# Geometry rows gathered by written-out transfers straight into their home, without row buffers and copies

## The edit

The geo stage is written out on GpSimd instead of looped: each of the 196 indirect transfers writes its 128 rows to `kept_g` directly, and takes its row numbers from `edge_s` without the copy into the window `win`. It waits for `base_out` ahead of the first one, and for the group four before it to have landed. SyncE's 49 copies, GpSimd's waits for them and the window copies go. Layer 1's consumers wait for the transfers instead of the copies.

```diff
-        rows_in = Slots(S, "rows_in", {"x0": (2 * GC, OC // GC), "l0": (GC, NG), "geo": (GC, NG), "l1": (2 * GC, NG),
+        rows_in = Slots(S, "rows_in", {"x0": (2 * GC, OC // GC), "l0": (GC, NG), "l1": (2 * GC, NG),
                                        "l2": (GC, NG), "l3": (GC, NG)})
...
-        rows_out = Slots(S, "rows_out", {"l0": (GC, NG), "l3": (GC, NG)})
+        rows_moved = Slots(S, "rows_moved", {"geo": (GC, NG), "l0": (GC, NG), "l3": (GC, NG)})
...
             steps(sp, [(flags("l0", flag_row(cont_d[0]), "l0_scanned"), 0),
-                       (keep("geo", lambda g: kept_g[:, chunks(g), :], lambda s: row[:, s, :, 0:GW]), 0), (results0, 9)])
+                       (results0, 9)])
...
             all_kept("l0")
             pool.wait_ge(S("l0_turned"), NG)
-            steps(pool, [(fetch("geo", [(res_g, edge_s[:, 1, :], 0)], []), 0)], unroll=2 * UNROLL)
-            all_kept("geo")
             for b in range(2):
                 pool.wait_ge(S(f"base_out{b}"), 32 * BASE_USES[b])
+            for g in range(NG):
+                s, k = g % FEW, g // FEW
+                if k:
+                    pool.wait_ge(rows_moved.sem(s), rows_moved.after("geo", s, k))
+                for c in range(g * GC, g * GC + GC):
+                    pool.indirect_dma_start(kept_g[:, c, :], None, res_g, bass.IndirectOffsetOnAxis(edge_s[:, 1, c:c + 1], 0))\
+                        .then_inc(rows_moved.sem(s), 16)
             results_out("l0")
...
             for s in range(FEW):
-                act.wait_ge(rows_kept.sem(s), rows_kept.end("geo", s))
+                act.wait_ge(rows_moved.sem(s), rows_moved.end("geo", s))
...
             for s in range(FEW):
-                dve.wait_ge(rows_kept.sem(s), rows_kept.end("geo", s))
+                dve.wait_ge(rows_moved.sem(s), rows_moved.end("geo", s))
```

More of the change, by code:

```diff
@@ L254, in build @@
         S = Sems(nc, ctx, "s")
-        rows_in = Slots(S, "rows_in", {"x0": (2 * GC, OC // GC), "l0": (GC, NG), "geo": (GC, NG), "l1": (2 * GC, NG),
+        rows_in = Slots(S, "rows_in", {"x0": (2 * GC, OC // GC), "l0": (GC, NG), "l1": (2 * GC, NG),
                                        "l2": (GC, NG), "l3": (GC, NG)})
-        rows_kept = Slots(S, "rows_kept", {"x0": (1, OC // GC), "l0": (3, NG), "geo": (1, NG), "l1": (1, NG), "l2": (1, NG),
+        rows_kept = Slots(S, "rows_kept", {"x0": (1, OC // GC), "l0": (3, NG), "l1": (1, NG), "l2": (1, NG),
                                          "put": (1, NG)})
-        rows_out = Slots(S, "rows_out", {"l0": (GC, NG), "l3": (GC, NG)})
+        rows_moved = Slots(S, "rows_moved", {"geo": (GC, NG), "l0": (GC, NG), "l3": (GC, NG)})
         rows_res = Slots(S, "rows_res", {"l0": (1, NG), "l1": (1, NG), "l2": (1, NG)})
@@ L540, in put_rows @@
             def put_rows(g, s, k):
-                sp.wait_ge(rows_out.sem(s), rows_out.after("l0", s, k)) if not (isinstance(k, int) and k == 0) else None
+                sp.wait_ge(rows_moved.sem(s), rows_moved.after("l0", s, k)) if not (isinstance(k, int) and k == 0) else None
                 sp.dma_start(row[:, s, :, 0:F], by_src[:, chunks(g), 3 * F:4 * F]).then_inc(rows_kept.sem(s), 16)
@@ L571, in window @@
                 hold(S(name), k + 1 + phase * WINDOWS)
-            phases = ("x0", "l0", "geo", "l1", "l2", "l3")
+            phases = ("x0", "l0", "l1", "l2", "l3")
             layers = ("l0", "l3")
@@ L599, in load @@
                         hold(S(name), g - FEW + 1)
-                    if tag in ("l0", "geo", "l1", "l2"):
+                    if tag in ("l0", "l1", "l2"):
                         hold(rows_kept.sem(s), rows_kept.after(tag, s, k))
@@ L623, in store @@
                         pool.indirect_dma_start(out, bass.IndirectOffsetOnAxis(win_p[:, turn, s, c:c + 1], 0),
-                                                of(s, c), None, bounds_check=N - 1, oob_is_err=False).then_inc(rows_out.sem(s), 16)
+                                                of(s, c), None, bounds_check=N - 1, oob_is_err=False).then_inc(rows_moved.sem(s), 16)
                 return store
@@ L628, in settled @@
                 for s in range(FEW):
-                    pool.wait_ge(rows_out.sem(s), rows_out.end(tag, s))
+                    pool.wait_ge(rows_moved.sem(s), rows_moved.end(tag, s))
             pool.wait_ge(S("src_in"), 48)
@@ L1160, in f @@
                     if tag == "l3":
-                        act.wait_ge(rows_out.sem(s), rows_out.after(tag, s, k))
+                        act.wait_ge(rows_moved.sem(s), rows_moved.after(tag, s, k))
                     for c in range(GC):
```

## What the kernel has to compute

```python
edge_index = jnp.stack([src, dst])
x = _layernorm(x + _L0_gnn_ref(x, edge_index, w, fc_w, fc_b, bias))          # attention over edges, 4 heads
x = _layernorm(x + _L1_gnn_ref(x, edge_weight, edge_attr_3, edge_index, ...)) # message from R(distance), Y(direction)
x = _layernorm(x + _L2_gnn_ref(x, edge_index, Wq, Wk, Wv, Wout))             # attention, 4 heads
x = _layernorm(x + _L3_gnn_ref(x, edge_attr_3, edge_index, W, b))            # 16 harmonics of direction x features, @ W
...
# in layer 1:
Y = spherical_harmonics(rel_vec)
Fj = features[src]
acc = acc + _NORM[i] * jnp.einsum('euv,ef,evi,ofi->euo', Rb[..., k], Yf, Fb, C)
out = out.at[dst].add(msg)
# in layer 3:
msg = node_features[sources][:, :, None] * Y[:, None, :]
agg = jax.ops.segment_sum(msg, targets, num_segments=n_atoms)
```

## Where the time went without the edit

| what | before |
|---|---|
| median of 3 runs | 2968.0 us |
| profiled execution, its time and its span | 2965.76 us, 2963.4 us |
| busy: TensorE, VectorE, ScalarE, GpSimd | 1701.7, 2095.7, 521.3, 2078.7 us |
| geo gathers `row<-res_g` (196): first and last start | 845.0, 1150.9 us |
| copies `kept_g<-row` (49): first and last issue | 867.3, 1153.6 us |
| layer 0's scan: first start | 919.9 us |
| layer 0's result stores (49): last issue | 1180.3 us |
| window copy ahead of layer 1's gathers: end | 1183.8 us |

### Profiler output for the unedited kernel

How to read it: one execution, slowest core, us unless ns; L and a number is a source line. 1 busy time by engine, 2 the same in 40 slices (tenths; PEclk the granted TensorE clock), 3 DMA queues, 4 the chain that set the end, 5 groups by cost and what they waited for, 6 DMA issues and landing times.

```text
span 2963.4 us, 35391 instructions
## 1 busy us (share of the span) xinstructions
PE 1701.7 (57%) x7305; PEld 1320.1 (45%) x7305; DVE 2095.7 (71%) x4139; ACT 521.3 (18%) x1857; POOL 2078.7 (70%) x2256
## 2 busy tenths in 40 slices
PE   0001101054425896689899985554599567777774
PEld 0000000044423554577777764443255356766663
DVE  7599978998787887699999995555653355555552
ACT  0001000133322221122222221000243301111111
POOL 7777777577764774777777764776577746677775
PEclk9999996555556656555555555555665578788876
DMA  8712221466641433111111111222122200000000
GB/s 63 77 38 60 43 63 23 104 156 156 146 100 42 93 87 92 20 25 27 29 28 27 27 27 30 39 37 39 24 48 47 51 11 13 17 18 16 17 18 10
DMA packets 408367, 147.23 MB, mean 50 GB/s; under 512 B 326006, under 2 KB 382217, under 8 KB 408296
## 3 DMA queue, kind: packets, MB, share of 16 engines
q1 hardware_dynamic: 301024, 63.98, 11.1%
q0 software_dynamic: 62720, 39.11, 8.3%
q10 hardware_dynamic: 44552, 43.40, 6.7%
HBM read 67.42 MB, written 66.20 MB: 45 GB/s over the span
## 4 chain that ended last, share of the span: by engine, by line
DVE 36%; issue 24%; POOL 18%; PE 12%; DMA 4%; ACT 2%; another core or an unknown queue 1%; DVEq 1%; SPq 1%; POOLq 0%; ACTq 0%
POOL row L609 13%; PE bank L956 8%; DVE late L1826 5%; POOL out L623 4%; DVE early L1466 4%; DVE early L1889 4%; DVE msg L1836 3%; DVE early L1467 3%; DVE msg L1833 1%; DMA row<-edge_x,win 1%; DVE early L1730 1%; PE bank L807 1%; DMA res_g<-idx_s 1%; DVE late L1816 1%
## 5 line engine op out<-in xcount | busy, mean ns | idle before, releaser
L609 POOL DMA_INDIRECT row<-states,win x784 | 746.5, 952 | 259.3 <-issue 220.3
L641 POOL DMA_INDIRECT row<-in_x,win x392 | 394.2, 1006 | 126.2 <-issue 115.5
L956 PE MATMUL bank<-late,zs 128*128 128x128 f32 x1568 | 278.5, 360 | 153.5 <-DVE msg L1899 143.8
L1730 DVE TENSOR_TENSOR_SCAN early<-flag,early,bank 32x512 f32<-32x512 f32 x192 | 241.2, 1256 | 151.1 <-DMA flag<-cont_d 67.8
L956 PEld LDWEIGHTS bank<-late,zs 128*128 128x128 f32 x1568 | 270.6, 273 | 165.8 <-issue 165.8
L1889 DVE TENSOR_TENSOR early<-bank,kept_g 128x2048 f32<-128x2048 f32 x49 | 112.3, 2291 | 249.8 <-PE bank L947 249.8
L739 PE MATMUL bank<-ident,early 128*128 128x128 f32 x116 | 38.5, 445 | 430.5 <-DVEq L1480 371.6
L609 POOL DMA_INDIRECT row<-edge_x,win x196 | 210.5, 1074 | 84.5 <-issue 50.6
L623 POOL DMA_INDIRECT out<-row,win_p x196 | 205.1, 1046 | 87.5 <-issue 57.2
L623 POOL DMA_INDIRECT out<-early,win_p x196 | 195.0, 995 | 92.2 <-issue 57.4
L609 POOL DMA_INDIRECT row<-res_g,win x196 | 208.4, 1063 | 66.3 <-issue 53.3
(11 more groups left out here) (372 smaller groups left out, 3786.7 us busy)
## 6 DMA issues: line engine op xcount, KB each, us to landing
flag<-cont_d SPq DMA_DIRECT2D x196, 64.0 KB
states<-early SPq DMA_DIRECT2D x49, 256.0 KB
row<-states,win POOLq DMA_INDIRECT x784
kept_g<-in_x ACTq DMA_DIRECT2D x39, 320.0 KB, 3.7
states<-kept_g ACTq DMA_DIRECT2D x39, 320.0 KB
out<-kept_g ACTq DMA_DIRECT2D x39, 320.0 KB
kept<-row SPq DMA_DIRECT2D x147, 64.0 KB
row<-in_x,win POOLq DMA_INDIRECT x392
```

The source lines that it names most:

```text
L609: pool.indirect_dma_start(dest, None, tab, bass.IndirectOffsetOnAxis(win[:, turn, j, slot, c:c + 1], 0))\
L641: pool.indirect_dma_start(row[:, s, c, j * F:(j + 1) * F], None, x, bass.IndirectOffsetOnAxis(win[:, turn, j, s, c:c + 1], 0))\
L956: last = pe.matmul(psum[1 + s % 2][:, 0:P].rearrange("p (c e) -> p c e", c=GC), w3_d[:, q, :], v3[:, q, :, :], start=(q == 0), stop=(q == 15))
L1730: v.tensor_tensor_scan(agg[:, s, :], flag[:, s, :], bank(s)[0:F, :], 0.0 if first else agg[:, (s - 1) % FEW, GE - 1:GE], ALU.mult, ALU.add)\
```

## A guess before measuring

Layer 0 was taken as bound by gathers and scan, near equal in pace, tied through SyncE's queue. Untied, 17 us from its groups and one or two from the tail: 2968 - 18 gives 2950 us, range 2932 to 2970.

## Timing with the edit

Faster: a run takes 0.56% less time than it did.

| | before | after |
|---|---|---|
| median (10 runs each) | 2967.55 us | 2950.86 us |
| profiled execution: span | 2963.4 us | 2949.8 us |
| geo gathers, first and last start | 845.0, 1150.9 us | 868.2, 1136.3 us |
| layer 0's scan, first start | 919.9 us | 920.5 us |
| layer 0's result stores, last issue | 1180.3 us | 1165.8 us |

The ratio is 0.9944 (95% interval 0.9935 to 0.9953): 16.7 us faster by the medians. The two profiled executions differ by 13.6 us in span: 14.9 us are won by the time that layer 1's first gather starts, and from there to the end the changed kernel took 1.3 us more (1778.8 and 1780.1 us).

What follows compares the result with a forecast made beforehand.

Steps and rivals of the forecast that it cites:

- the gathers would leave the path: Layer 0, GpSimd: 196 geometry gathers start about 867 us, end at 1112 to 1142 instead of 1151, and no longer bound.
- Layer 0's own pace: Layer 0's groups: TensorE's matmuls, 4.9 us a group, plus 0.2 to 0.3 of short waits for VectorE, estimated 5.1 us.
- The sum of 0.37 us in each of 45 groups, 17 us: Layer 0: about 5.47 us a group falls to 5.1, over some 45 groups, saving 17 us.
- the pace of one stretch in the middle, 5.47 us: Layer 0 before: four groups in the 21.9 us between two landings on the chain, taken as the groups' pace.
- The one or two us more that it gave to the tail: End of layer 0, behind the last copy: one or two us saved besides the 17.
- Flags or stores: SyncE's queue in layer 0: flags, geometry copies and result stores in turn; gathers and scan hold each other up through it.
- The way to slower: Layer 0, GpSimd: written-out gathers at 1.9 us each, 372 us, end at 1239 and give 3024 us; slower 0.08.

## Afterwards

### Why the prediction was right, and which of its steps was off

- **The main cause.** Before, three things shared SyncE's queue in order: the flags for layer 0's scan, the copy of a geometry group, which waited for GpSimd's gathers to land, and the store of layer 0's results. The gathers came every 5.5 us a group; layer 0 by itself needs 4.8 to 5.2. Once the gathers' head start of 8 groups was used up, the results were stored too late, and VectorE waited 15.4 us for its result buffers between 1000 and 1180 us. After the change it waits 0, and layer 1's first gather starts 14.9 us earlier; the kernel is 16.7 us faster (ratio 0.9944, 0.9935 to 0.9953).
- **What shows it.** With the kernel before changed in nothing but that these stores go out from ScalarE's queue, VectorE's waits for them fell to 0.3 us, and the scans of the second half came every 4.87 us instead of 5.5. Layer 0, from its first scan to layer 1's first gather, became 8.6 to 9.1 us shorter, of the 15.6 to 16.8 that the whole change brings, and the kernel some 7 us faster (ratio 0.9974, 0.9963 to 0.9984). So the stores' place is the cause of the waits, but moving them brings only a part of the gain. The experiments ran on two further chips, where the kernel before takes 2976.7 and 2976.5 us, and the kernel with the moved stores was traced on another chip than the kernel before.
- **A place in the queue, not issue time.** The Trainium skill, "DMA: Bandwidth & Descriptors", section "Issuing engines are not separate DMA queues", says that transfers from several engines run on the same 16 DMA engines and that issuing from more than one saves only issue time. By that the moved stores should have brought issue time alone; here VectorE's waits of 15.4 to 18.7 us for them went, and the measurement decides: what they were spared is a place behind a transfer that waits. The transfers' own cost was nothing measurable: 49 copies put back into the changed kernel without their waits for gathers left the time at 2958.4 us, against 2958.1 without them.
- **That the gathers would leave the path: right.** The prediction had them end at 1112 to 1142 us; the last started at 1136.3. They cost what they cost before, 1.07 us and a gap of 0.3. GpSimd then waited 31.2 us for layer 0's last stores, but it did so before the change too; what shows that they left the path is that SyncE's 87.7 us of waits for geometry rows and VectorE's 15.4 us for stores are gone.
- **Layer 0's own pace: estimated too slow by a little.** The prediction had 5.1 us a group from TensorE's busy time; the scans came every 4.84 us from the 25th to the 49th. TensorE's busy time depends on its granted clock: at 0.50 (the 1.2 GHz level) on the third chip, between 1100 and 1140 us, it was busy 40.00 of 40 us and the scans came every 5.1 to 5.2 us. At 0.76 on the first chip, between 1060 and 1100 us, TensorE was busy 32.8 of 40 us and VectorE 36.0, and the scans came every 4.9 us.
- **The sum of 0.37 us in each of 45 groups, 17 us: right only in its product, by luck.** This step failed. Not 45 groups lost 0.37 us each: up to the 24th scan both kernels ran at 4.79 us a group, alike. The tie cost nothing while the gathers were groups ahead, and then 0.63 us in each of 24 groups (5.48 - 4.84), 15.2 us. The prediction took the pace of one stretch in the middle, 5.47 us, for the whole stage, and with it too slow a pace for what is left; the two errors cancelled. The one or two us more that it gave to the tail were 0.5: from the last scan to layer 1's first gather it took 18.6 us before and 18.1 after.
- **Flags or stores.** The prediction named the queue, but spoke of the flags first. No wait of VectorE for a flag shows in layer 0 behind its first scans before the change; it waited for stores.
- **The loss had several conditions, and taking any one away undid most of the waits.** Written-out gathers without window copies, still into the row buffers with all copies and waits, gave a ratio of 0.9985 (0.9975 to 0.9994), some 4 us: the last gather then started 223.0 instead of 230.7 us behind the first scan, and VectorE's waits for stores fell from 18.7 to 3.8 us. The waits on gathers put back into the changed kernel, without copies and windows, also gave waits of 3.8 us and kept most of the gain, with a ratio of 0.9958 (0.9943 to 0.9973). Neither the waits nor the copies alone bring the loss back; it took the waits together with gathers that were late by the window copies, by their own copies and by a stand of 26.6 us for free row buffers. How much each of these delays counts by itself is not shown.
- **The way to slower did not happen.** Written-out gathers were to cost 1.9 us each in the worst case; they cost 1.07.
- **Not a matter of the clock.** On the third chip the kernel before was granted the higher clock between 1060 and 1140 us (0.59 and 0.63 against 0.54 and 0.50) and still ran 5.50 us a scan from the 25th to the 49th, against 4.94.
- **Open.** Why the kernel with the moved stores stays some 9 us (by the ratios, 0.9974 and 0.9945) to 12 us (by the medians) above the changed one. In the traces 6 to 8 us of this lie in layer 0: 2.2 to 2.7 behind its last scan, and about 3 in the scans from the 6th to the 24th, which came every 4.98 us at a granted clock of 0.58 against 4.79 at 0.64. One profile does not tell whether they always do.

### What to carry to other kernels

A transfer that waits for its data holds back everything behind it in the same queue. List for each queue what waits for what: a store that frees a buffer, or a load that feeds the fastest engine, should not stand behind a transfer whose data come from a slower producer. A producer with a head start ties nothing until the head start is used up, so measure the pace at several points of a stage before multiplying it by the number of rounds. Where two sides tie each other up, a part of the tie taken out alone shows what it brings alone, and not its share of the whole; and lengths are best counted from a point ahead of the tie.

### What the runs showed of the hardware

The first scans of layer 0 came 3.7, 3.7, 5.2 and 6.5 us apart in some executions and 2.8, 2.4, 2.8 and 5.7 us in others, without an edit that touched them: the same unchanged kernel before showed 3.7, 3.7, 5.2, 6.5 on the first chip and 3.7, 2.8, 2.8, 5.6 on the third. They go with TensorE's granted clock from the first to the fifth scan: 0.62 to 0.64 in the five slow openings, 0.83 in the middle one, 0.96 in the two fast ones. In the 40 us ahead of the first scan the clock was 0.50 in all eight traces, and TensorE was busy 7.5 to 7.6 us of them in every one, so what it did there does not tell them apart.

The work ahead of layer 0 took longer on the other chips: the first geometry copy of the kernel before went out at 867.3 us on the first and at 880.5 us on the third. So times were compared only by their ratio to the kernel before on the same chip.
